# A graph layer with max pooling: first neighbours below node 127 picked by one-hot products instead of row gathers

## The chip, the cores and the metric

The kernel runs on one core of one Trainium2 chip. The metric is the device time of one execution in microseconds (us), the median of several. Its engines run side by side, each through its own list of instructions in order, and wait for each other by semaphores: TensorE (PE: matrix products, weight loads apart as PEld), VectorE (DVE), ScalarE (ACT), GpSimd (POOL: here it issues the gathers) and SyncE (SP: here it issues loads). SBUF is the working memory of 128 partitions, PSUM the memory into which TensorE writes, in 8 banks of 128x512 fp32.

## The reference

For each of 8 items there are x (1024 nodes of 128 features) and adj (1024x1024, 0 or 1). Each node takes its first 25 neighbours in order of index, the maximum of their features (and 0 if it has at most 25), and goes through one linear layer, a residual and a layer norm:

```python
scores = jnp.where(mask, pri, neg_inf)            # pri = -index
vals, idx = jax.lax.top_k(scores, 25)
feats = jnp.where((vals > neg_inf)[..., None], x[idx], neg_inf)
agg = feats.max(axis=2)
agg = jnp.where((degree <= 25)[..., None], jnp.maximum(agg, 0.0), agg)
out = relu(concat([x, agg]) @ W + b)
x = layernorm(x + out)
```

A node has 2 neighbours or so at high indices and some 60 at low ones, so most lists are short.

## The kernel before, in words

All is done item by item, 8 in all, in a pipeline: step n (`step` for TensorE and ScalarE, `step_of` for VectorE) works on four items at once. Item n + 2 gets its order of nodes, item n + 1 its lists of neighbours, item n's rows are gathered, and item n - 1 is finished. Steps 2 to 5 run in a loop, the others are written out; steps 6 and 7 are called late, since there is no item n + 2 any more.

- **Order of nodes.** VectorE (`make_mask`, two quarters of four) and ScalarE (`make_mask`, the other two) turn adj, transposed, into a bf16 mask. TensorE (`pack_bits`, L397) packs 8 neighbours into one number and counts them. VectorE sorts the nodes into classes by list length (`classify`), TensorE sums how many stand before each (`rank_nodes`, L407 to L415), and VectorE makes the permutation (`make_perm`: `picked` L830, then perm L840). TensorE reorders the packed bits by it (`sort_keys`, L441 and L442); ScalarE copies them out (`copy_keys`).
- **Lists.** The 1024 sorted nodes stand in 8 tiles of 128, longest lists first. Tile 0 is the head. VectorE finds the highest keys in eights (`top_eights`), expands them to node numbers and folds the list of the few long nodes into columns that shorter ones leave empty (`fold`, `share`), and writes the indices (`to_index`).
- **Gathers.** GpSimd issues one indirect DMA for each column of indices (`gather`, L340): 128 rows of 128 features. An item takes 36: 14 for the head, then 6, 5, 4, 2, 1, 1 and 3 for the tiles 1, 2, 3, 5, 6, 7 and 4. It waits for the index and, tile by tile, until VectorE has freed the rows of the item before (`free_rows`).
- **Maxima.** VectorE folds the head (`reduce_head`) and the other tiles (`reduce_tiles`: tiles 1 to 3 in step n, the late ones 4 to 7 at the start of step n + 1).
- **Back into order and on.** VectorE splits agg into three bf16 parts (`split_rest`, `split_low`); TensorE puts them back into the nodes' order by products with the transposed permutation perm_t (`turn_agg`, L468, 48 products of 512 columns), which ScalarE makes (`transpose_perm`); ScalarE copies the result (`copy_turned`, L608). TensorE makes the linear layer from x (`linear_self`, L482 and L484) and from agg (`linear_agg`, L490), VectorE the residual and the statistics (`layer_norm`, L1040 to L1048), ScalarE the root and the last scaling into y (`root`, `normalise`), from where it is stored.

If a list breaks the limits that the fold assumes, a spare path gathers 25 rows for each of the 8 tiles of that item.

The order on each engine is written out in `step` and `step_of`; no scheduler moves anything. The two places that matter here: TensorE runs pack_bits(n + 2), linear_self(n - 1), rank_nodes(n + 2), turn_agg(n - 1), spread_rank(n + 2), linear_agg(n - 1), sort_keys(n + 2). ScalarE runs its mask of n + 2, the copies of packed bits, normalise(n - 2), the eight pairs of perm_t with the two copies of the turned agg between them, rank rows, root(n - 1), copies of keys.

## Time and profile before

| what | us |
|---|---|
| median of 3 runs | 432.51 (431.1 to 433.1) |
| the profiled execution's own time | 432.61 |
| its span, first to last instruction | 430.9 |
| mean granted clock of TensorE | 0.755 |
| VectorE busy | 326.1 (76%), 1056 instructions |
| GpSimd busy | 297.2 (69%), 304 instructions |
| TensorE busy, products | 277.1 (64%), 2488 |
| ScalarE busy | 227.8 (53%), 280 |
| chain that ended last: GpSimd's gathers | 31% of the span |
| issue to landing, a gather and a store by ScalarE | 3.0 each |

The chain that ended last is followed back from the last instruction, each time to what released it. GpSimd's busy time counts only the 1.03 us of a gather; the time between two of them is put down to issue, so 69% is not idle third. A step is best read engine by engine in order of time. The granted clock has two levels, 0.50 (1.2 GHz) and 1.00 (2.4 GHz); what lies between is a mean.

### The profile page before, as it was taken

How to read it: one execution, taken by the hardware profiler on the slowest of the kernel's cores; microseconds unless marked ns; L12 is line 12 of the kernel's file. 1: busy time of each engine (PE TensorE's matmuls, PEld its weight loads, DVE VectorE, ACT ScalarE, POOL GpSimd, SP SyncE). 2: the span in 40 equal slices, each digit the busy share in tenths (PEclk: the TensorE clock that was granted, in tenths of full speed). 3: DMA queues.
4: the chain of work that ended last, by engine and by line, in shares of the span. 5: the costliest groups of instructions: out<-in, count | busy, mean ns of one | idle time of the engine just before them, and what ended most of it. 6: DMA issues, size and time to landing. Idle time of an engine off the chain costs nothing.

```text
span 430.9 us, 7440 instructions
## 1 busy us (share of the span) xinstructions
PE 277.1 (64%) x2488; PEld 188.2 (44%) x2488; DVE 326.1 (76%) x1056; ACT 227.8 (53%) x280; POOL 297.2 (69%) x304
## 2 busy tenths in 40 slices
PE   0674660899926995369907992699822943290991
PEld 0364450676823565245904682456610422150441
DVE  3498998889994999389868989499928793409745
ACT  1593579873958574983847793867440102010302
POOL 1017877788777777777777777777777777777720
PEclk9998595688975699559975897569955975596597
DMA  8989292177239712891237823142161215321411
GB/s 312 408 321 313 71 395 75 50 280 245 55 102 348 238 49 63 286 343 43 58 99 278 302 56 102 54 137 54 50 201 48 50 49 166 86 49 49 127 51 50
DMA packets 36312, 65.86 MB, mean 153 GB/s; under 512 B 5681, under 2 KB 22449, under 8 KB 36274
## 3 DMA queue, kind: packets, MB, share of 16 engines
q1 hardware_dynamic: 18994, 42.34, 27.0%
q0 software_dynamic: 9216, 18.89, 16.0%
q10 hardware_dynamic: 8064, 4.19, 3.3%
q8 instruction: 15, 0.25, 0.2%
q14 instruction: 23, 0.19, 0.2%
HBM read 61.20 MB, written 4.19 MB: 152 GB/s over the span
## 4 chain that ended last, share of the span: by engine, by line
DVE 37%; POOL 31%; issue 15%; PE 7%; DMA 6%; DVEq 1%; ACT 1%; POOLq 1%; SPq 0%; another core or an unknown queue 0%
POOL rows L340 31%; DVE perm L840 4%; DMA rows<-in_table,index 4%; DVE agg L722 3%; DVE head L722 3%; DMA raw<-in_adj_t 3%; PE bank L468 3%; DVE tops L857 2%; DVE mask L806 2%; DVE near L730 1%; DVE found L732 1%; DVE tops L730 1%; DVE high L822 1%; DVE keys_left L732 1%; PE bank L482 1%
## 5 line engine op out<-in xcount | busy, mean ns | idle before, releaser
L340 POOL DMA_INDIRECT rows<-in_table,index x288 | 295.3, 1025 | 115.3 <-issue 99.5
L468 PE MATMUL bank<-perm_t,agg 128*128 128x512 bf16 x128 | 51.4, 401 | 29.2 <-DVE lowest L1032 29.2
L441 PE MATMUL bank<-bits,perm 128*128 128x128 bf16 x512 | 61.2, 225 | 2.6 <-DVE perm L840 2.6
L442 PE MATMUL bank<-high,perm 128*128 128x128 bf16 x512 | 61.2, 221 | 0.0
L397 PE MATMUL bank<-pack,mask 128*128 128x17 bf16 x512 | 17.0, 174 | 62.0 <-DVE mask L806 51.9
L722 DVE TENSOR_REDUCE agg<-rows 128x128 f32<-128x384 f32 (+3 forms) x40 | 31.1, 805 | 33.6 <-DMA rows<-in_table,index 33.4
L598 ACT ACTIVATE distance<-rank_row,cst 128x1024 f16<-128x1024 f16 x48 | 54.7, 1139 | 3.1 <-ACT y L619 3.1
L608 ACT COPY agg_t<-bank 128x512 f32<-128x512 f32 x16 | 9.4, 586 | 82.3 <-PE bank L468 82.2
L441 PEld LDWEIGHTS bank<-bits,perm 128*128 128x128 bf16 x512 | 50.7, 99 | 4.8 <-issue 2.9
L602 ACT ACTIVATE perm_t<-distance 128x1024 bf16<-128x1024 f16 x48 | 50.7, 1057 | 1.5
L468 PE MATMUL bank<-perm_t,rest 128*128 128x512 bf16 x128 | 51.1, 399 | 0.0
L442 PEld LDWEIGHTS bank<-high,perm 128*128 128x128 bf16 x512 | 50.8, 99 | 0.1
L468 PE MATMUL bank<-perm_t,lowest 128*128 128x512 bf16 x128 | 50.7, 396 | 0.0
L482 PE MATMUL bank<-bias_row,ones_row 1*128 1x512 f32 x32 | 30.5, 1051 | 20.0 <-DVE z L1040 16.6
L397 PEld LDWEIGHTS bank<-pack,mask 128*128 128x128 bf16 x512 | 15.1, 101 | 63.9 <-DVE mask L806 44.6
L612 ACT ACTIVATE std<-mean_var,eps 128x4 f32<-128x4 f32 x16 | 4.8, 298 | 65.0 <-DVE mean_var L1048 65.0
L484 PEld LDWEIGHTS bank<-w_self,xt_in 128*128 128x128 f32 x128 | 27.1, 313 | 22.2 <-issue 22.2
L468 PEld LDWEIGHTS bank<-perm_t,agg 128*128 128x128 bf16 x128 | 13.1, 103 | 45.8 <-issue 32.8
L484 PE MATMUL bank<-w_self,xt_in 128*128 128x128 f32 x128 | 31.8, 426 | 0.0
L589 ACT ACTIVATE mask<-mask 128x2048 bf16<-128x2048 bf16 x16 | 30.6, 1910 | 0.5
L587 ACT ACTIVATE mask<-raw 128x2048 bf16<-128x2048 int32 x16 | 30.5, 1909 | 0.0
L619 ACT ACTIVATE y<-z,shift,inv_std 128x128 f32<-128x128 f32 x60 | 24.7, 486 | 10.4 <-DVE shift L1057 6.1
(100 smaller groups left out, 489.6 us busy)
## 6 DMA issues: line engine op xcount, KB each, us to landing
raw<-in_adj_t SPq DMA_DIRECT2D x32, 1024.0 KB, 9.7
rows<-in_table,index POOLq DMA_INDIRECT x288, 3.0
xt_in<-in_x_t SPq DMA_DIRECT2D x8, 512.0 KB
x_in<-in_x SPq DMA_DIRECT2D x8, 512.0 KB
out<-y ACTq DMA_DIRECT2D x15, 256.0 KB, 3.0
out<-y SPq DMA_DIRECT2D x1, 256.0 KB, 2.8
cst<-in_const ACTq DMA_DIRECT2D x1, 247.5 KB, 4.7
w_self<-in_w SPq DMA_DIRECT2D x1, 64.0 KB
```

What stands on the lines that cost most here:

```text
L340: pool.indirect_dma_start(dst, None, table, bass.IndirectOffsetOnAxis(ap=idx, axis=0)).then_inc(done, 16)
L397: last = nc.tensor.matmul(bits_ps(t // 3)[:, t % 3, j, :], mask[:, j, t * P:(t + 1) * P], pack[:, :], start=True, stop=True)
L441: nc.tensor.matmul(dst, weights, bits[:, t, :, 0:GB], start=(t == 0), stop=False)
L442: last = nc.tensor.matmul(dst, weights, high[:, t, :], start=False, stop=(t == T - 1))
L468: last = nc.tensor.matmul(aggt_ps[h][:, :], part, turned, start=(r == 0 and k == 0), stop=(complete and r == tiles[-1] and k == 2))
L482: nc.tensor.matmul(out_ps[h][:, :], ones_row[:, :], bias_row[:, :], start=True, stop=False)
L484: last = nc.tensor.matmul(dst, xt_in[:, t * P:(t + 1) * P], w_self[:, :], start=False, stop=False)
L587: nc.scalar.activation(quarter, raw[:, 2 * q:2 * q + 2, :], ACT.Sign).then_inc(s_sign, 1)
L589: nc.scalar.activation(quarter, quarter, ACT.Square).then_inc(s_mask[q], 1)
L598: nc.scalar.activation(distance[:, t % 2, :], rank_row[:, side, :], ACT.Abs, bias=cst[:, CONST["minus_node"][0] + t:CONST["minus_node"][0] ...
L602: nc.scalar.activation(perm_t[:, side, t, :], distance[:, t % 2, :], ACT.Relu, bias=1.0, scale=-1.0).then_inc(s_permt, 1)
L722: return v.tensor_reduce(dst, src.rearrange("p k c -> p c k"), AX.X, ALU.max)
```

## The change

Before packing, TensorE multiplies the first block of the mask (nodes 0 to 127) with a constant matrix `first`, which leaves 1 only at each node's first neighbour among nodes 0 to 126 (and a mark in row 127 where there is none); ScalarE turns that into a one-hot bf16 block `nearest` (`make_nearest`). Packing subtracts this neighbour from the bits, so lists are one shorter. The rows of the first neighbours are made on TensorE as products of `nearest` with the first 127 rows of x, split into three bf16 parts (`first_rows`, six products; the split is made once, in step 0, by `split_first_x` from a new input `x_first` loaded into z). ScalarE copies them into agg_t (`copy_first_rows`, in place of `copy_turned`), and VectorE takes the maximum with the turned agg out of PSUM (`merge_first_rows`). With shorter lists the tiles need 13, 5, 4, 3, 1, 1, 1 and 2 gathers, 30 for 36; the top-eight chains have three rounds for four; the head is folded in place; other nodes share gathers by way of a constant that masks partitions (`merge_host`). y is gone: ScalarE scales z in place, and the next layer norm waits for the store. The loops of TensorE, ScalarE and VectorE are written out as steps; GpSimd's and SyncE's stay loops.

```diff
+LEVELS = S - 1
+SLOTS = [LEVELS, 6, 4, 3, 3, 2, 1, 1]
+FULL = 6
+SIXTH = 6
+HEAD_COLUMNS = [7, 8, 10, 12, 13, 14]
+HEAD_ENDS = {6: 120, 7: 96, 8: 64, 13: 32}
+SHARED = {"first": (1, 2, 36), "head": (0, 4, 120), "last": (7, 5, 40)}
+STARTS = {host: a for _, host, a in SHARED.values()}
+ROTATE = [(P - STARTS.get(t, 0)) % P for t in range(T)]
+GATHERS = [FULL + len(HEAD_COLUMNS) + 1, 5, 4, 3, 2, 1, 1, 1]
 FIRST = [sum(GATHERS[:t]) for t in range(T + 1)]
...
+    first = np.where(p[:, None] == p[None, :], 1.0, np.where(p[:, None] < p[None, :], -2.0, 0.0))
+    first[:, NONE] = -1.0
+    first[NONE, NONE] = 0.0
+    put("first", first)
...
+                wait(pe, s_rank, n)
+                wait(pe, s_above, n)
+                wait(pe, s_aggt, 2 * (n - 3))
+                pe.wait_ge(s_mask[0], n + 1)
+                for h in range(2):
+                    nc.tensor.matmul(aggt_ps[h][:, :], first[:, :], mask[:, 0, h * HN:(h + 1) * HN],
+                                     start=True, stop=True).then_inc(s_first, 1)
                 wait(pe, s_row, n)
...
+                for j in range(1, T):
...
+                for t in range(T):
+                    if t % 4 == 0:
+                        pe.wait_ge(s_nearest, 2 * n + t // 4 + 1)
+                    nc.tensor.matmul(bits_ps(t // 3)[:, t % 3, 0, :], mask[:, 0, t * P:(t + 1) * P],
+                                     pack[:, :], start=True, stop=False)
+                    last = nc.tensor.matmul(bits_ps(t // 3)[:, t % 3, 0, :], nearest[:, n % 4, t * P:(t + 1) * P],
+                                            unpack[:, :], start=False, stop=True)
                 last.then_inc(s_packed, 1)
...
+            def first_rows(n):
+                pe.wait_ge(s_split, 1)
+                pe.wait_ge(s_keys, 3 * min(n + 3, B))
+                for h in range(2):
+                    for k in range(3):
+                        last = nc.tensor.matmul(banks[4 + h][:, :], first_x[:, k, n * C:(n + 1) * C],
+                                                nearest[:, n % 4, h * HN:(h + 1) * HN], start=(k == 0), stop=(k == 2))
+                    last.then_inc(s_picked, 1)
...
+                    first_rows(n - 1)
...
+            def make_nearest(n):
+                wait(act, s_picked, 2 * (n - 3))
+                for h in range(2):
+                    act.wait_ge(s_first, 2 * n + h + 1)
+                    nc.scalar.activation(nearest[:, n % 4, h * HN:(h + 1) * HN], aggt_ps[h][:, :], ACT.Relu,
+                                         bias=cst[:, CONST["none"][0]:CONST["none"][1]]).then_inc(s_nearest, 1)
...
-            def copy_turned(n, h):
-                act.wait_ge(s_turned, 2 * n + h + 1)
-                wait(act, s_lin, 2 * (n - 1) + h + 1)
-                nc.scalar.copy(agg_t[:, h * HN:(h + 1) * HN], aggt_ps[h][:, :]).then_inc(s_aggt, 1)
+            def copy_first_rows(n):
+                for h in range(2):
+                    act.wait_ge(s_picked, 2 * n + h + 1)
+                    wait(act, s_lin, 2 * (n - 1) + h + 1)
+                    nc.scalar.copy(agg_t[:, h * HN:(h + 1) * HN], banks[4 + h][:, :]).then_inc(s_picked_row, 1)
...
+                    make_nearest(n + 2)
                     copy_bits(n + 2)
-                if not (isinstance(n, int) and n < 2):
+                if not first:
+                    copy_first_rows(n - 1)
...
+            def split_first_x(step):
+                v.wait_ge(s_first_x, 16)
+                whole = z[:, :, :].rearrange("p t c -> p (t c)")
+                left = rest[:, :, :].rearrange("p t c -> p (t c)")
+                step(v.tensor_tensor(left, whole, upper(whole), ALU.subtract))
+                step(v.tensor_copy(first_x[:, 0, :], upper(whole)))
+                step.settle(step.done - 1)
+                step(v.tensor_copy(first_x[:, 1, :], upper(left)))
+                step(v.tensor_tensor(first_x[:, 2, :], left, upper(left), ALU.subtract))
+                step.settle()
+                v.sem_inc(s_split, 1)
...
+                seventh, f1, f2, f3, f4, f5, sixth = range(FULL, FULL + 7)
+                assert f4 - f1 == f5 - f2
+                both = head[:, 0:2, :]
+                step(v.tensor_tensor(both, rows[:, f1:f4 + 1:f4 - f1, :], rows[:, f2:f5 + 1:f5 - f2, :], ALU.max))
+                step(reduce_slots(agg[:, 0, :], rows[:, 0:FULL, :]))
                 step.settle(step.done - 1)
+                step(v.tensor_tensor(head[0:64, 0, :], head[0:64, 0, :], rows[0:64, f3, :], ALU.max))
+                step(v.tensor_tensor(head[64:128, 1, :], head[64:128, 1, :], rows[64:128, f3, :], ALU.max))
+                step(v.tensor_copy(keep[96:128, :], rows[96:128, sixth, :]))
+                step.settle(step.done - 1)
+                step(v.tensor_tensor(agg[0:120, 0, :], agg[0:120, 0, :], rows[0:120, sixth, :], ALU.max))
+                step(v.tensor_tensor(head[96:128, 1, :], head[96:128, 1, :], rows[96:128, seventh, :], ALU.max))
+                step.settle(step.done - 1)
+                step(v.tensor_tensor(agg[0:96, 0, :], agg[0:96, 0, :], rows[0:96, seventh, :], ALU.max))
+                step.settle(step.done - 1)
+                step(v.tensor_copy(head[0:64, 2:4, :], head[64:128, 0:2, :]))
+                step.settle()
                 v.sem_inc(s_free[0], 1)
-                step(reduce_slots(agg[32:64, 0, :], head[32:64, 0:3, :]))
-                step(reduce_slots(agg[0:32, 0, :], head[0:32, :, :]))
+                step(v.tensor_tensor(head[0:64, 0:2, :], head[0:64, 0:2, :], head[0:64, 2:4, :], ALU.max))
+                step.settle()
+                step(v.tensor_copy(head[0:32, 2, :], head[32:64, 1, :]))
+                step(v.tensor_tensor(agg[0:64, 0, :], agg[0:64, 0, :], head[0:64, 0, :], ALU.max))
+                step.settle(step.done - 1)
+                step(v.tensor_tensor(head[0:32, 1, :], head[0:32, 1, :], head[0:32, 2, :], ALU.max))
+                step.settle()
+                step(v.tensor_tensor(agg[0:32, 0, :], agg[0:32, 0, :], head[0:32, 1, :], ALU.max))
...
+            def merge_host(step, agg, t, row, start, parts=slice(0, P), other=None):
+                return step(v.scalar_tensor_tensor(out=agg[parts, t, :], in0=row[parts, :], scalar=const_of(f"from_{start}")[parts, :],
+                                                   in1=agg[parts, t, :] if other is None else other[parts, :],
+                                                   op0=ALU.min, op1=ALU.max))
...
-                wait(v, s_y, 2 * (n - 1) + h + 1)
+                wait(v, s_out[h], 16 * n)
...
+            def merge_first_rows(n):
+                for h in range(2):
+                    v.wait_ge(s_turned, 2 * n + h + 1)
+                    v.wait_ge(s_picked_row, 2 * n + h + 1)
+                    half = agg_t[:, h * HN:(h + 1) * HN]
+                    v.tensor_tensor(half, aggt_ps[h][:, :], half, ALU.max).then_inc(s_aggt, 1)
...
                         make_index(step, n + 1, 1 - side)
+                    merge_first_rows(n - 1)
                     reduce_head(step, n, side)
```

On TensorE in step 1, between the last quarter of the mask and the rank sums of item 3 (bank7 and bank2 take the linear layer of item 0), the kernel before has:

```order
L397 MATMUL bank0<-pack,mask 128x17 [waits mask_made_3]
...
L397 MATMUL bank2<-pack,mask 128x17 x2
L482 MATMUL bank7<-bias_row,ones_row 128x512 [waits x_t_loaded]
L484 MATMUL bank7<-w_self,xt_in 128x128 x4
L482 MATMUL bank2<-bias_row,ones_row 128x512 [waits bits_copied,x_t_loaded]
L484 MATMUL bank2<-w_self,xt_in 128x128 x4
L407 MATMUL bank3<-same,before 128x216 [waits rank_made,above_kept,classes_made]
```

And the changed kernel:

```order
L440 MATMUL bank1<-pack,mask 128x18 [waits first_neighbours_made]
L442 MATMUL bank1<-unpack,nearest 128x18
...
L452 MATMUL bank4<-nearest,first_x 128x512 [waits keys_copied,parts_of_first_x_made]
L452 MATMUL bank4<-nearest,first_x 128x512 x2
L452 MATMUL bank5<-nearest,first_x 128x512 x3
L538 MATMUL bank7<-bias_row,ones_row 128x512 [waits x_t_loaded]
L540 MATMUL bank7<-w_self,xt_in 128x128 x4
L538 MATMUL bank2<-bias_row,ones_row 128x512 [waits bits_copied,x_t_loaded]
L540 MATMUL bank2<-w_self,xt_in 128x128 x4
L462 MATMUL bank3<-same,before 128x224 [waits rank_made,above_kept,classes_made]
```

The last quarter is no longer what the pack ends with; the first block follows it, which waits for `nearest`, and six products of 512 columns (`first_x`) stand ahead of `linear_self`.

On VectorE in step 1, from the index of item 2 to the first layer norm of item 0, the kernel before has (spare path left out):

```order
L891 TENSOR_SCALAR index<-near,cst 128x94 [waits vector_steps]
...
L962 TENSOR_TENSOR head<-rows 128x128 [waits rows_gathered_0]
L722 TENSOR_REDUCE head<-rows 128x128
...
L974 COPY agg<-head 32x128
L722 TENSOR_REDUCE agg<-head 32x128 [waits vector_steps]
L722 TENSOR_REDUCE agg<-head 32x128
L1040 SCALAR_TENSOR_TENSOR z<-bank7,x_in 128x512 [waits linear_made,x_loaded]
```

And the changed kernel, from behind the spare path on:

```order
L1172 TENSOR_TENSOR agg_t<-bank6,agg_t 128x512 [waits rows_of_first_neighbours_copied,agg_turned]
L1172 TENSOR_TENSOR agg_t<-bank3,agg_t 128x512 [waits rows_of_first_neighbours_copied,agg_turned]
L1048 TENSOR_TENSOR head<-rows 128x256 [waits rows_gathered_0]
L779 TENSOR_REDUCE agg<-rows 128x128
L1051 TENSOR_TENSOR head<-head,rows 64x128 [waits vector_steps]
...
L1066 TENSOR_TENSOR agg<-agg,head 64x128
L1068 TENSOR_TENSOR head<-head 32x128 [waits vector_steps]
L1070 TENSOR_TENSOR agg<-agg,head 32x128 [waits vector_steps]
L1146 SCALAR_TENSOR_TENSOR z<-bank7,x_in 128x512 [waits linear_made,x_loaded]
```

Two instructions on 512 columns stand ahead of the head fold now, and they wait for `agg_turned` (TensorE's `turn_agg`).

On ScalarE in step 2, from the end of its mask on, the kernel before has:

```order
L589 ACTIVATE mask<-mask 128x2048 [waits signs_made]
L298 REGISTER_ALU [waits bits_packed]
L559 CAST bits<-bank0 128x408 [waits keys_sorted]
...
L606 REGISTER_ALU
L608 COPY agg_t<-bank6 128x512 [waits linear_made,agg_turned]
L598 ACTIVATE distance<-rank_row,cst 128x1024 [waits perm_t_made,agg_turned,rank_row_copied]
```

And the changed kernel:

```order
L652 ACTIVATE mask<-mask 128x2048 [waits signs_made]
L621 ACTIVATE nearest<-bank6,cst 128x512 [waits first_neighbours_summed,rows_of_first_neighbours_made]
L621 ACTIVATE nearest<-bank3,cst 128x512 [waits first_neighbours_summed]
L615 CAST bits<-bank0 128x432 [waits keys_sorted,bits_packed]
...
L672 COPY agg_t<-bank4 128x512 [waits linear_made,rows_of_first_neighbours_made]
L672 COPY agg_t<-bank5 128x512 [waits linear_made,rows_of_first_neighbours_made]
```

The two passes for `nearest` come between mask and packed bits, and the copies into agg_t have moved from among the perm_t pairs to ahead of them, and now wait for the first-neighbour products.

## Rows read from the trace of the kernel before

**Rows 1.** The page's groups: line, engine, operation, tiles, count | busy us, mean ns | idle before.
```profile
L340 POOL DMA_INDIRECT rows<-in_table,index x288 | 295.3, 1025 | 115.3 <-issue 99.5
```

**Rows 2.** GpSimd in order of time: start us, duration us, instruction, [idle before it, releaser].
```profile
30.53 1.09 POOL L340 DMA_INDIRECT rows<-in_table,index  x1 [27.88 <-issue]
...
130.28 0.94 POOL L340 DMA_INDIRECT rows<-in_table,index  x1 [0.30 <-issue]
...
366.64 0.94 POOL L340 DMA_INDIRECT rows<-in_table,index  x1 [0.30 <-issue]
...
412.29 0.94 POOL L340 DMA_INDIRECT rows<-in_table,index  x1 [0.30 <-issue]
```

**Rows 3.** VectorE in order of time, the steps of items 4 and 5.
```profile
242.50 0.38 DVE L830 TENSOR_TENSOR picked<-bank,same 128x216 f32<-128x216 f32 x1
...
252.38 0.32 DVE L962 TENSOR_TENSOR head<-rows 128x128 f32<-128x128 f32 x1 [0.54 <-issue]
...
259.73 0.67 DVE L1040 SCALAR_TENSOR_TENSOR z<-bank,x_in 128x512 f32<-128x512 f32 x1
...
261.63 2.34 DVE L722 TENSOR_REDUCE agg<-rows 128x128 f32<-128x768 f32 x2
...
264.32 0.69 DVE L1040 SCALAR_TENSOR_TENSOR z<-bank,x_in 128x512 f32<-128x512 f32 x1
...
265.96 0.38 DVE L1048 BATCH_NORM_AGGREGATE mean_var<-stats 128x2 f32<-128x6 f32 x4
...
274.73 0.93 DVE L722 TENSOR_REDUCE agg<-rows 128x128 f32<-128x384 f32 x2 [4.16 <-DMA rows<-in_table,index]
```

**Rows 4.** ScalarE in order of time, ends of step 1, and steps 4 and 5.
```profile
125.43 0.30 ACT L612 ACTIVATE std<-mean_var,eps 128x4 f32<-128x4 f32 x1 [4.32 <-DVE mean_var L1048]
...
246.07 0.59 ACT L608 COPY agg_t<-bank 128x512 f32<-128x512 f32 x1 [2.98 <-PE bank L468]
...
251.25 0.59 ACT L608 COPY agg_t<-bank 128x512 f32<-128x512 f32 x1 [0.33 <-PE bank L468]
...
273.21 1.91 ACT L589 ACTIVATE mask<-mask 128x2048 bf16<-128x2048 bf16 x1
```

**Rows 5.** TensorE in order of time, from the pack's end to the rank sums, step 5.
```profile
275.70 2.07 PE L482 MATMUL bank<-bias_row,ones_row 1*128 1x512 f32 x2
...
284.50 0.36 PE L407 MATMUL bank<-same,before 128*128 128x216 bf16 x1 [0.72 <-DVE above L819]
...
286.74 0.41 PE L415 MATMUL bank<-above,ones 128*128 128x27 bf16 x8
```

**Rows 6.** Windows: us, busy of each engine with counts, granted clock, DMA share, GB/s.
```profile
93.00:94.00 1.00, 1.00 (x8) 1.00 (x8) 1.00 (x7) 1.00 (x2) 0.92 (x1) 0.73 1.10 430
94.00:95.00 1.00, 1.00 (x3) 0.59 (x3) 1.00 (x8) 0.97 (x2) 0.77 (x1) 0.50 0.98 381
...
230.50:234.50 4.00, 4.00 (x14) 2.28 (x10) 2.59 (x17) 3.07 (x8) 3.03 (x4) 0.50 1.02 376
...
240.70:251.00 10.30, 10.30 (x54) 4.69 (x51) 10.00 (x40) 7.14 (x8) 7.99 (x8) 1.00 0.56 190
```

**Rows 7.** TensorE in order of time, `linear_self` in the late step 6.
```profile
307.58 1.12 PE L482 MATMUL bank<-bias_row,ones_row 1*128 1x512 f32 x2
...
308.63 1.16 PE L484 MATMUL bank<-w_self,xt_in 128*128 128x128 f32 x8
```

**Rows 8.** Groups with shapes kept apart, as in rows 1.
```profile
L608 ACT COPY agg_t<-bank 128x512 f32<-128x512 f32 x16 | 9.4, 586 | 82.3 <-PE bank L468 82.2
...
L722 DVE TENSOR_REDUCE agg<-rows 128x128 f32<-128x768 f32 x8 | 11.4, 1425 | 0.0
...
L999 DVE TENSOR_TENSOR agg<-agg,rows 64x128 f32<-64x128 f32 x16 | 4.7, 291 | 0.5
...
L1040 DVE SCALAR_TENSOR_TENSOR z<-bank,x_in 128x512 f32<-128x512 f32 x16 | 10.9, 680 | 5.2 <-PE bank L490 5.0
```

**Rows 9.** TensorE in order of time, `linear_self` of the last item.
```profile
398.32 2.04 PE L482 MATMUL bank<-bias_row,ones_row 1*128 1x512 f32 x2 [10.66 <-DVE z L1040]
```

More of the change, by code:

```diff
@@ L147, in constants, with gnn_kernel @@
     return c
-def gnn_kernel(nc, x, x_t, table, adj_t, w, bias, const, out):
+def gnn_kernel(nc, x, x_t, x_first, table, adj_t, w, bias, const, out):
     with ExitStack() as ctx:
@@ L362, in gathers @@
                         pool.sem_clear(s_free[t])
-                    if first and t == 1:
-                        pool.wait_ge(s_index, 3)
-                    columns = (list(range(FULL)) + list(range(FOLD, FOLD + NF)) if t == 0 else
-                               [column(t, k) for k in range(GATHERS[t])])
-                    for k, col in enumerate(columns):
+                    for k, col in enumerate(columns(t)):
                         if first and t == 0 and k == FULL:
                             pool.wait_ge(s_index, 2)
+                        if first and t == 0 and k == GATHERS[0] - 1:
+                            pool.wait_ge(s_index, 3)
                         gather(rows[:, FIRST[t] + k, :], index[:, side, col:col + 1], s_rows[t])
@@ L663, in _ @@
             copy_keys(0, sort_groups(0)[1:])
+            make_nearest(1)
             copy_bits(1)
@@ L669, in _ @@
             step(1, 1)
-            with act.Fori(1, B // 2 - 1) as pair:
-                for side in range(2):
-                    step(2 * pair + side, side)
+            for n in range(2, B - 2):
+                step(n, n % 2)
             step(B - 2, 0, late=True)
             step(B - 1, 1, late=True)
-            for g, tiles in enumerate(LAST):
-                if g in (0, len(LAST) - 1):
-                    normalise(B - 2, 0 if g == 0 else 1)
+            copy_first_rows(B - 1)
             for h in range(2):
-                copy_turned(B - 1, h)
+                normalise(B - 2, h)
             for h in range(2):
@@ L710, in _ @@
             setup = Steps()
-            for dst, name in ((pack, "pack"), (before, "before"), (base, "base"), (power, "power")):
+            for dst, name in ((pack, "pack"), (first, "first"), (unpack, "unpack"), (before, "before"), (base, "base"),
+                              (power, "power")):
                 setup(v.tensor_copy(dst[:, :], const_of(name)))
@@ L738, in top_eights @@
                         step.settle(made)
-                assert not others
+                for work in others:
+                    step.settle()
+                    step(work())
             def expand(step, a, b):
@@ L967, in reduce_head @@
-                made = step(reduce_slots(head[:, 1, :], rows[:, r0:r1, :]))
-                step.settle(made - 1)
-                step(v.tensor_tensor(agg[THIRD, 0, :], head[THIRD, 0, :], last[THIRD, :], ALU.max))
-                for i in range(1, 4):
-                    step(v.tensor_copy(head[0:32, 3 + i, :], head[32 * i:32 * i + 32, 3, :]))
-                step.settle(made)
-                step(v.tensor_copy(head[0:64, 2, :], head[64:128, 1, :]))
-                step(v.tensor_copy(agg[96:128, 0, :], head[96:128, 0, :]))
@@ L996, in reduce_tiles @@
-                for t, (host, slot, a, b) in LAST_SLOT.items():
-                    if max(t, host) in tiles and SLOTS[t] > 1:
-                        step.settle(made.get(t))
-                        step(v.tensor_tensor(agg[a:b, t, :], agg[a:b, t, :], rows[a:b, FIRST[host] + slot, :], ALU.max))
+                    if whole > 2:
+                        made = step(reduce_slots(agg[:, t, :], src))
+                    elif whole == 2:
+                        made = step(v.tensor_tensor(agg[:, t, :], src[:, 0, :], src[:, 1, :], ALU.max))
+                    else:
+                        made = step(v.tensor_copy(agg[:, t, :], src[:, 0, :]))
@@ L1086, in step_of @@
                     classify(step, n + 2)
+                if first:
+                    split_first_x(step)
                 if not first:
@@ L1119, in _ @@
             make_perm(step, 1)
-            step_of(step, 0, 0, first=True)
-            step_of(step, 1, 1)
-            step.end()
-            with v.Fori(1, B // 2 - 1) as pair:
-                step = Steps()
-                for side in range(2):
-                    step_of(step, 2 * pair + side, side)
-                step.end()
-            step = Steps()
-            step_of(step, B - 2, 0, late=True)
-            step_of(step, B - 1, 1, late=True, last=True)
+            for n in range(B):
+                step_of(step, n, n % 2, late=n >= B - 2, last=n == B - 1)
+                if n % 2:
+                    step.end()
+                    step = Steps()
             for g, tiles in enumerate(LAST):
```

267 lines of the change are left out of this document (146 added, 121 removed).

## The prediction

> **What bounds the kernel now.** I read the page first for the chain of waits, then the instructions of GpSimd in order of time, then VectorE's, ScalarE's and TensorE's in one step of the steady part, and last the table by windows for TensorE's clock. Times in us.
>
> The reader should see first that GpSimd never stops. It issues 288 row gathers of 1.03 on average [rows 1], the first at 30.53 and the last at 412.29 [rows 2], with 0.3 between two of them throughout. That is 382.7 in all, 1.33 a gather. Item 2 begins at 130.28 and item 7 at 366.64 [rows 2], so an item takes (366.64 − 130.28) / 5 = 47.3. In the same part VectorE stands idle for 4.16 until the last rows have landed [rows 3]. So gathers set the period, and VectorE follows.
>
> But a second loop lies close behind. Call E the end of the second half's layer-norm statistics in a step: 265.96 + 0.38 = 266.34 [rows 3]. ScalarE waits for E (its root), copies keys, and makes half of the next item's mask until 273.21 + 1.91 = 275.12, 8.8 after E [rows 4]. TensorE packs the last quarter and begins `linear_self` at 275.70; the rank sums run from 284.50 to 286.74 + 0.41 = 287.15 [rows 5], 20.8 after E. From there VectorE's selection, head fold and layer norms lead to the next E. VectorE's first instruction on the rank sums, `picked`, starts at 242.50 in that step and E follows 23.8 later [rows 3]; 0.7 of the 20.8 was a wait for VectorE. So the loop closes in 20.1 + 23.8 = 43.9 at the shortest, only 3.4 under the 47.3. What matters is what the change does to this loop, more than what it does to GpSimd.
>
> **GpSimd.** 36 gathers an item become 30, 48 fewer in all. At 1.33 each that is 63.8. If nothing else bound, the profiled time of 432.6 (span 430.9 and 1.7 around it; the median shown is 432.5) would fall to 369. This is the floor. An item would take 30 × 45.65 / 35 = 39.1, by the 35 starts of the last item [rows 2].
>
> **The loop after the change, piece by piece, from E.**
> - ScalarE's root, keys and mask as before: 8.8.
> - New: `make_nearest`, two 128x512 passes out of PSUM, stands behind the mask in ScalarE's queue. Its nearest row is the copy of agg_t out of PSUM, 0.586 [rows 8]; two make 1.1. TensorE's first-block products wait for it: 0.5 for the tail of the pack against 0.6 now (the quarter is packed meanwhile).
> - New: `first_rows`, six products of 512 columns, stands in TensorE's queue ahead of `linear_self`. Between ScalarE's copies of the two halves of a turned item, at 246.07 and 251.25 [rows 4], TensorE runs 24 bf16 products of 512 columns at full clock, 0.216 each: a column a cycle. Six take 1.3 at 2.4 GHz and 2.6 at 1.2.
> - `linear_self` as now: 284.50 − 275.70 less a wait of 0.7 is 8.1 at the granted clock of 0.50 [rows 5, 6]. In a late step, at full clock, one half took 1.12 + 1.16 = 2.3 [rows 7], so both 4.5.
> - Rank sums 2.6 at 1.2 GHz [rows 5], 1.3 at 2.4.
> - `turn_agg`: 48 such products, 10.4 at full clock [rows 6]. So far only ScalarE waited for this. New: VectorE waits for it, since `merge_first_rows` stands between the index and the head fold. VectorE comes there about 9.0 after the rank sums (9.9 now, 242.50 to 252.38 [rows 3], less one round of the top-eight chain and two small copies), so the second merge starts at 10.4: the new wait is 0.7, and behind it stand head fold, layer norms and reductions.
> - The second merge, 128x512 out of PSUM: 0.68 by the z instruction [rows 8]. Bounds: 0.59 (ScalarE's copy) and 1.4 (twice the z); I take 0.7, its nearest row.
> - Head fold: 252.38 to 259.73, 7.35 now [rows 3]. It becomes one six-slot reduction of 1.43 [rows 8] and thirteen small instructions at about 0.3 (the 64-partition maximum is 0.29 [rows 8]), two of them twice as wide: 5.4. Bounds 5 and 6.
> - Layer norm of the first half 1.9 and of the second 2.0 [rows 3] as now; tiles 1 and 2 between them, 2.69 now, 2.5 with one slot less in each and one small instruction more.
>
> The sum is 8.8 + 1.1 + 0.5 + 10.4 + 0.7 + 5.4 + 1.9 + 2.5 + 2.0 = 33.3, and the TensorE stage beside it: 2.6 + 8.1 + 2.6 = 13.3 at 1.2 GHz, 1.3 + 4.5 + 1.3 = 7.1 at 2.4. The loop is 46.6 or 40.4 by TensorE's clock. Both are longer than the 39.1 of the gathers, so the bound moves from GpSimd to this loop, and VectorE will wait for rank sums instead of rows.
>
> **Which clock.** In the shown windows the clock is 0.50 during `linear_self` (230.5 to 234.5, TensorE busy throughout) and 1.00 in `turn_agg` (240.7 to 251) [rows 6]. In step 1 `linear_self` follows directly on the sorting products, and the clock fell in its middle, to a mean of 0.73 in the microsecond from 93 and 0.50 in the next, with TensorE busy throughout both [rows 6]. So these fp32 products neither raise nor hold the clock in this trace; the bf16 rank and turning products do. `first_rows` puts 2.6 of dense bf16 work ahead of `linear_self`: that may raise the clock for part of it, or not. I take the middle, 43.5 a step. The Trainium skill (TensorE: Matmul & The Clock Gate, "Part 1: The HAM clock gate") says that half rate is the default and that sustained activity of the array releases it. By that rule alone a stage that is busy throughout would run at full clock and a step would take the 40.4; the rows just named speak against it.
>
> **The other edits.** ScalarE: its two copies move to an earlier place and two passes come in; at 53% of the span (the table above), 28.5 an item, it stays far under 43 with 1.1 more. z in place of y: the next layer norm waits for the store of the item before; ScalarE issues that ahead of its eight perm_t pairs, the layer norm comes at the end of the step, and what ScalarE does between covers a store. Uncovered, its landing (3.0 in the page's DMA issues) would stand in the loop. One more instruction in `classify` and one in the limits (0.2 each) lie in VectorE's wait for rank sums. The loops of TensorE, ScalarE and VectorE are written out: no gain counted, though VectorE's idle at the loop's turn goes. Counted over the inputs, no list breaks a limit, so the spare path (200 gathers an item) isn't entered.
>
> **The whole.** In step 1 E is at about 125.4 (the root starts at 125.43) [rows 4]. Up to there VectorE is nearly full: it saves two head folds (3.9) and one round of each list for two items (some 4), and gains the split of `x_first`, four passes over 1024 columns (up to 1.4 each by twice the z): 122.5, between 119 and 126. Four steps follow: 122.5 + 4 × 43.5 = 296.5. Item 6's gathers start when the head's rows come free, which is 1.7 before the fold's end and so 1.7 + 1.9 + 2.5 + 2.0 = 8.1 before that E: 288.4. Items 6 and 7 have no mask to make and run at GpSimd's pace: item 7 starts at 288.4 + 39.1 = 327.5. From item 7's start to the end is 430.9 − 366.64 = 64.3 now. It rests on TensorE, which begins `linear_self` at 398.32 [rows 9] after the head fold and the first z; one gather less (1.25) and a shorter fold (1.9) go, a wait for the merge (0.8) comes: 62. End of span 389.5, time 391.
>
> **Rivals.**
> 1. The clock stays at 1.2 GHz through `first_rows` and `linear_self` in every step: 122.5 + 4 × 46.6 + 31 + 62 + 1.7 = 403.6. For it: fp32 work never raised it. Against: dense bf16 stands ahead of it now. Chance 0.25.
> 2. The clock is full there, or the gathers still bind: 122.5 + 4 × 40.4 + 94.7 = 379, at best the floor of 369. For it: the new dense products. Against: the fall inside step 1. Chance 0.18.
> 3. Slower than before: the clock is down in `turn_agg` too. VectorE now waits for it, so each step pays its 10.4 again: 46.6 + 10.4 = 57, and 122.5 + 228 + 94.7 = 445. It decides from a step of 54 (122.5 + 4 × 54 + 94.7 = 433). Against: full clock in the window of `turn_agg`, whose work hasn't changed. Chance 0.04.
> 4. Something unseen stalls (waits between engines grown by 3 to 5 a step, instruction fetch of the written-out loops): 412 to 430. Chance 0.06.
>
> **How the numbers follow.** The forecast, clock partly up, has 0.47 and spans 384 to 398. With rivals 1 and 2 and the bounds of the prologue (3 either way) and of the merge (0.7 × 4), the range is 376 to 410. Within 0.5% of before is what a measurement can't tell from no change. Faster by more: 0.93; within: 0.02; slower: 0.05.
>
> **What would show it.** Right: gathers of 30 an item with gaps at an item's start; VectorE idle before `picked` <- TensorE's rank sums, and a short wait of the first-row merge for `turn_agg`; steps of 43 to 44; a head fold of 5.4. Wrong: GpSimd still without gaps and steps near 39 (the loop is shorter than I think); steps over 47 with the clock down in `turn_agg` (rival 3); ScalarE without idle time (its round is longer than 37).

## The result, and the profile after

The kernel after the change takes 406.18 (median of 4 runs, 405.37 to 407.98) against 431.81 of the kernel before beside it (4 runs): a ratio of 0.941, 95% interval 0.937 to 0.945. The forecast was 391, the range 376 to 410; rival 1, the clock at 1.2 GHz throughout `first_rows` and `linear_self`, had 403.6. The profiled execution has a span of 404.1.

The page after: busy times, the chain that ended last, and the gathers' group, which answers to [rows 1].

```profile
PE 296.2 (73%) x2616; PEld 193.8 (48%) x2616; DVE 298.3 (74%) x1013; ACT 236.5 (59%) x296; POOL 258.1 (64%) x256
...
PE 46%; DVE 30%; ACT 11%; issue 9%; DMA 3%; SPq 0%; DVEq 0%; ACTq 0%
...
L373 POOL DMA_INDIRECT rows<-in_table,index x240 | 256.1, 1067 | 121.2 <-issue 86.5
```

240 gathers instead of 288, and the chain of the end is no longer GpSimd's but TensorE's and VectorE's. GpSimd in order of time, as [rows 2] (start, duration, instruction, idle before it):

```profile
160.52 0.94 POOL L373 DMA_INDIRECT rows<-in_table,index  x1 [3.99 <-DVEq L1062]
...
206.10 0.94 POOL L373 DMA_INDIRECT rows<-in_table,index  x1 [5.54 <-DVEq L1062]
...
252.64 0.94 POOL L373 DMA_INDIRECT rows<-in_table,index  x1 [6.53 <-DVEq L1062]
...
298.24 0.94 POOL L373 DMA_INDIRECT rows<-in_table,index  x1 [5.52 <-DVEq L1062]
...
339.76 0.94 POOL L373 DMA_INDIRECT rows<-in_table,index  x1 [0.30 <-issue]
```

These are the first gathers of items 3 to 7. Before items 3 to 6 GpSimd now waits 4.0 to 6.5 for VectorE to free the head's rows. Now one step of the loop, from the end of the statistics (167.31) to the next one (212.89). ScalarE, as [rows 4]:

```profile
167.34 0.30 ACT L676 ACTIVATE std<-mean_var,eps 128x4 f32<-128x4 f32 x1 [3.73 <-DVE mean_var L1154]
...
174.18 1.91 ACT L652 ACTIVATE mask<-mask 128x2048 bf16<-128x2048 bf16 x1
176.00 1.25 ACT L621 ACTIVATE nearest<-bank,cst 128x512 bf16<-128x512 f32 x2
```

TensorE, as [rows 5]:

```profile
177.53 2.72 PE L452 MATMUL bank<-nearest,first_x 128*128 128x512 bf16 x6
180.18 2.07 PE L538 MATMUL bank<-bias_row,ones_row 1*128 1x512 f32 x2
182.18 2.08 PE L540 MATMUL bank<-w_self,xt_in 128*128 128x128 f32 x8
...
188.06 0.39 PE L462 MATMUL bank<-same,before 128*128 128x224 bf16 x1
```

And VectorE, as [rows 3]:

```profile
190.43 0.39 DVE L918 TENSOR_TENSOR picked<-bank,same 128x224 f32<-128x224 f32 x1 [5.85 <-PE bank L470]
...
200.73 0.69 DVE L1172 TENSOR_TENSOR agg_t<-bank,agg_t 128x512 f32<-128x512 f32 x1 [1.07 <-PE bank L524]
201.34 0.41 DVE L1048 TENSOR_TENSOR head<-rows 128x256 f32<-128x256 f32 x1
...
206.87 0.67 DVE L1146 SCALAR_TENSOR_TENSOR z<-bank,x_in 128x512 f32<-128x512 f32 x1
...
212.51 0.38 DVE L1154 BATCH_NORM_AGGREGATE mean_var<-stats 128x2 f32<-128x6 f32 x4
```

VectorE's wait for rows in the steps has become one of 5.85 for the rank sums (5.9 to 6.3 in the four steps), and a short one of 1.07 for `turn_agg`. TensorE's clock by windows, as [rows 6] (stretch, busy with count, granted clock, DMA share, GB/s; TensorE's products alone):

```profile
180.00:184.00 4.00, 4.00 (x11) 0.50 0.96 319
184.00:188.00 4.00, 4.00 (x12) 0.50 0.85 280
188.00:190.00 2.00, 2.00 (x20) 0.63 0.71 166
...
191.00:200.00 9.00, 9.00 (x43) 1.00 0.24 75
```

TensorE is busy throughout `linear_self`, at 1.2 GHz; the clock rises only in the rank sums. `first_rows` ahead of it runs at 1.2 GHz too: its six products take 2.72, which take 1.46 at full clock (a row of the added dense products below).

### The profile page after: what moved, and what is told of

Its sections match the earlier page's. It is cut to its first block, busy times and chain, and to the rows that moved or that the text cites. A ratio compares the mean times of both kernels' runs of the same rounds, so it can differ in the third digit from the quotient of the medians.

```text
span 404.1 us, 7455 instructions
## 1 busy us (share of the span) xinstructions
PE 296.2 (73%) x2616; PEld 193.8 (48%) x2616; DVE 298.3 (74%) x1013; ACT 236.5 (59%) x296; POOL 258.1 (64%) x256
## 4 chain that ended last, share of the span: by engine, by line
PE 46%; DVE 30%; ACT 11%; issue 9%; DMA 3%; SPq 0%; DVEq 0%; ACTq 0%
PE bank L524 22%; PE bank L540 7%; PE bank L538 7%; ACT mask L650 6%; DVE agg L779 5%; PE bank L452 4%; DVE stats L1151 3%; DMA raw<-in_adj_t 3%; DVE z L1146 2%; ACT keys L638 2%; ACT nearest L621 2%; DVE perm_t L1036 2%; PE bank L467 1%; DVE mean_var L1154 1%; DVE tops L948 1%
## 5 line engine op out<-in xcount | busy, mean ns | idle before, releaser
L373 POOL DMA_INDIRECT rows<-in_table,index x240 | 256.1, 1067 | 121.2 <-issue 86.5
L497 PE MATMUL bank<-bits,perm 128*128 128x128 bf16 x512 | 58.2, 219 | 2.6 <-DVE perm L928 2.5
L498 PE MATMUL bank<-high,perm 128*128 128x128 bf16 x512 | 58.2, 219 | 0.0
L1172 DVE TENSOR_TENSOR agg_t<-bank,agg_t 128x512 f32<-128x512 f32 x16 | 11.0, 692 | 32.6 <-PE bank L524 30.9
L779 DVE TENSOR_REDUCE agg<-rows 128x128 f32<-128x384 f32 (+2 forms) x32 | 30.3, 968 | 0.2 <-DVE agg L1074 0.2
L435 PE MATMUL bank<-pack,mask 128*128 128x18 bf16 x448 | 15.0, 174 | 20.7 <-ACT mask L652 16.5
L425 PE MATMUL bank<-mask,first 128*128 128x512 bf16 x16 | 6.8, 522 | 29.9 <-DVE mask L876 29.9
L928 DVE TENSOR_SCALAR perm<-count,rank 128x1024 bf16<-128x1024 f16 (+2 forms) x72 | 27.1, 449 | 0.0
L682 ACT ACTIVATE z<-z,shift,inv_std 128x128 f32<-128x128 f32 x60 | 24.7, 484 | 3.2 <-ACT z L682 3.2
```

The costliest lines, as they stand in the source:

```text
L373: pool.indirect_dma_start(dst, None, table, bass.IndirectOffsetOnAxis(ap=idx, axis=0)).then_inc(done, 16)
L497: nc.tensor.matmul(dst, weights, bits[:, t, :, 0:GB], start=(t == 0), stop=False)
L498: last = nc.tensor.matmul(dst, weights, high[:, t, :], start=False, stop=(t == T - 1))
L779: return v.tensor_reduce(dst, src.rearrange("p k c -> p c k"), AX.X, ALU.max)
L928: ins = v.tensor_scalar(perm[:, t, a:b], count[:, a:b], rank[:, t:t + 1], None, ALU.is_equal)
```

## The experiments

Ratios are to the kernel before. Steps are read from the starts of items' first gathers, or from the ends of statistics.

**What sets the step.** First, `linear_self` out of the loop:

```diff
                 if not first:
                     first_rows(n - 1)
-                    for h in range(2):
-                        linear_self(n - 1, h, newest)
+                    if late:
+                        for h in range(2):
+                            linear_self(n - 1, h, newest)
...
                     spread_rank(n + 2)
                 if not first:
+                    if not late:
+                        for h in range(2):
+                            linear_self(n - 1, h, newest)
                     for h in range(2):
                         linear_agg(n - 1, h)
```

> In steps 1 to 5 linear_self stands behind turn_agg and spread_rank instead of ahead of the rank sums. Theory A (the loop through TensorE's stage ahead of the rank sums, at 1.2 GHz, sets the step): the 8.1 of linear_self goes out of the loop; VectorE's wait before picked (5.85 in step 3) goes to about 0, then its own work and GpSimd are next; linear_self runs after turn_agg, at full clock 4.5, hidden by the head fold of 5.5. A gather costs 40.0 / 30 = 1.33, so a step can't fall under about 40.3: steps of 40.3 to 41 for 46.05, 4 or 5 of them: 404.1 - 4 x 5.4 = 382, between 379 and 387. Theory B (GpSimd's gathers still set the step; the gaps before items 3 to 6 are only a side effect): 404, no change. Theory C (linear_self only changes place in the same chain, since linear_agg and the layer norm must wait for it): 404 to 410.

Measured: 384.43, ratio 0.889 (0.885 to 0.893), span 382.0, inside A's 379 to 387. VectorE's list of waits has no `picked` any more, and GpSimd waits nowhere over 0.5 between those gathers: items 3 to 6 start at 156.43, 197.19, 237.95 and 278.61, 40.7 apart. Two of these starts, where the kernel after had gaps:

```profile
156.43 0.94 POOL L373 DMA_INDIRECT rows<-in_table,index  x1 [0.31 <-issue]
...
278.61 0.94 POOL L373 DMA_INDIRECT rows<-in_table,index  x1 [0.30 <-issue]
```

B and C fall. Second, ScalarE's masks ahead of its roots:

```diff
-                if n >= 2 and not late:
-                    make_mask(n + 2)
...
                     copy_ranks(n + 2, side)
+                if 1 <= n < B - 3:
+                    make_mask(n + 3)
                 if not first:
                     for h in range(2):
                         root(n - 1, h)
```

> ScalarE makes its two quarters of the next item's mask ahead of the two roots instead of after the copies of keys; TensorE's order is unchanged. Theory A: the loop loses the 7.6 of mask behind the end of statistics; TensorE's last quarter of packing then waits for VectorE's two quarters and nearest (about 172.5 for 177.5 in step 3), so first_rows starts 5 earlier and picked 4.4 earlier: steps of 41.6 for 46.05, 404.1 - 4 x 4.4 = 386, between 382 and 392. Theory B (gathers bind): 404. Theory C (ScalarE is not in the loop, only beside it): 404, or a little above since the first root is later.

Measured: 383.10, 0.886 (0.884 to 0.888), inside A's 382 to 392 and three under its middle. The trace shows something that A had not counted. TensorE in that run, the same step:

```profile
168.25 2.72 PE L452 MATMUL bank<-nearest,first_x 128*128 128x512 bf16 x6
170.90 1.41 PE L538 MATMUL bank<-bias_row,ones_row 1*128 1x512 f32 x2
172.24 1.16 PE L540 MATMUL bank<-w_self,xt_in 128*128 128x128 f32 x8
```

Packing now runs straight into `first_rows`, without the idle 3.15 that lay in it before, and the clock rises at the start of `linear_self`. It rises about there in three of the four steps; in the first of them it stays at 0.50 to the end (2.07 and 2.08 again). Items start 41.1 apart here, so gathers set this pace too, and how much of the three is the clock's isn't shown. Third, can gathers be added free of charge?

```diff
+                if 2 <= n <= 5:
+                    wait(pool, s_extra, 48 * (n - 2))
+                    for k in range(3):
+                        gather(extra[:, k, :], index_x[:, k:k + 1], s_extra)
...
-            with pool.Fori(1, B // 2) as pair:
-                gathers(2 * pair, 0)
-                gathers(2 * pair + 1, 1)
+            for n in range(2, B):
+                gathers(n, n % 2)
...
```

> GpSimd issues three more gathers, whose rows nobody reads, at the end of each of items 2 to 5 (its loop over pairs of items is written out for that). Theory A: GpSimd has gaps of 3.99, 5.54, 6.53 and 5.52 before items 3 to 6, and three gathers (4.0) fit into them: 404, at most 406; the gaps shrink to between 0.3 and 2.5. Theory B (GpSimd binds): 4 x 4.0 more, 420.

Measured: 406.42, 0.939 (0.934 to 0.944), the time of the kernel after. Twelve more gathers went into the gaps. GpSimd at the starts of items 4 to 6:

```profile
206.66 0.95 POOL L376 DMA_INDIRECT rows<-in_table,index  x1 [1.77 <-DVEq L1070]
...
253.20 0.95 POOL L376 DMA_INDIRECT rows<-in_table,index  x1 [2.81 <-DVEq L1070]
...
298.78 0.94 POOL L376 DMA_INDIRECT rows<-in_table,index  x1 [0.64 <-issue]
```

Last, the edit of the first experiment on the kernel before.

> The kernel before the change, with linear_self behind turn_agg and spread_rank in steps 1 to 5 as in the run of the same name on the kernel after. Theory A (gathers set the step of 47.3 there, the loop through TensorE is 43.9): nothing to gain, 432, at best 430. Theory B (taking 8 off TensorE's stage helps whatever binds): 410 to 415.

Measured: 430.83, 1.000 (0.998 to 1.002): nothing, as A said. VectorE's largest wait, of the kernel before and of this one (total, times, longest):

```profile
DVE agg L722 <- DMA rows<-in_table,index: 33.4, 10, 7.3
```

```profile
DVE agg L725 <- DMA rows<-in_table,index: 32.4, 10, 9.5
```

There VectorE waits for rows, with and without the edit. The same 8 are worth nothing before the change and 22 after it.

**The clock.** Dense products that nobody reads, in TensorE's idle time while it packs (with a wait until the keys are copied out of the bank that they write):

```diff
                 for j in range(1, T):
+                    if n >= 4 and j in (4, 6):
+                        pe.wait_ge(s_keys, 3 * n)
+                        keep_warm({4: 2, 6: 7}[j], banks[4])
```

> TensorE gets nine dense products of 512 columns whose result nobody reads (2 while it waits for the third quarter of the mask, 7 while it waits for the fourth) in steps 2 to 5; nothing else is changed. Theory A, the granted clock is what keeps the stage long, and it rises when TensorE has been busy with 16-bit products for some microseconds: first_rows at 1.00 takes 1.4 for 2.7, linear_self starts at 1.00 and, as in step 1, falls back in its middle: 5 to 6.5 for 8.1; steps of 42 to 44 for 46.05, total 392 to 398. If linear_self held the clock: 4.5, total 388. Theory B: the clock falls in linear_self whatever stood ahead of it, and at once: only first_rows gains, 1.3 a step, total 399. Theory C (the stage isn't in the loop): 404.

Measured: 386.55, 0.895 (0.890 to 0.900), better than A's 392 to 398 and near the 388 that it gave for a clock held through `linear_self`. The same stage as above:

```profile
171.87 1.46 PE L455 MATMUL bank<-nearest,first_x 128*128 128x512 bf16 x6
173.26 1.12 PE L541 MATMUL bank<-bias_row,ones_row 1*128 1x512 f32 x2
174.31 1.16 PE L543 MATMUL bank<-w_self,xt_in 128*128 128x128 f32 x8
175.40 1.12 PE L541 MATMUL bank<-bias_row,ones_row 1*128 1x512 f32 x2
176.45 1.16 PE L543 MATMUL bank<-w_self,xt_in 128*128 128x128 f32 x8
177.44 0.26 PE L465 MATMUL bank<-same,before 128*128 128x224 bf16 x1
```

`linear_self` takes 4.2 for 7.9, at full clock to its end here; in three other steps its last group fell back (1.58, 1.97 and 2.08 for 1.16). So the fp32 products do keep the clock for a while, against the reading in the prediction that they don't hold it. That raised the question which of them lets it fall. About half of `linear_self`'s time goes into two products that use one row of the array (1*128 in the rows above), with which the bias is added; each fp32 product stands as two records in these rows (x2 for one, x8 for four). So they were left out:

```diff
-                nc.tensor.matmul(out_ps[h][:, :], ones_row[:, :], bias_row[:, :], start=True, stop=False)
                 for t, dst in out_tiles(h):
-                    last = nc.tensor.matmul(dst, xt_in[:, t * P:(t + 1) * P], w_self[:, :], start=False, stop=False)
+                    last = nc.tensor.matmul(dst, xt_in[:, t * P:(t + 1) * P], w_self[:, :], start=(t == 4 * h), stop=False)
```

> The two bias products of linear_self (2.07 each for 1x512 fp32 by one row of ones, half of its 7.9) are left out, and with them the bias. Theory A (TensorE's fp32 products as such leave the clock at 0.50): the x products stay at 2.08 a half, the stage is 4.0 shorter, steps of 42.1 for 46.05, 406 - 4 x 4 = 390, between 388 and 394. Theory B (it is the bias products, which use one of the array's 128 rows, that keep the clock down): the x products rise to 1.16 in the second half, 1 us more a step, 386.

Measured: 382.89, 0.886 (0.884 to 0.889), below both theories: the eight products with x (x16 in the trace) take 1.99 to 3.09 in the steps, where they took some 4 at the low clock. Then products of the same length over 128 rows:

```diff
-        ones_row = sb("ones_row", [1, P], F32)
+        ones_row = sb("ones_row", [P, P], F32)
...
-        bias_row = sb("bias_row", [1, 4 * C], F32)
+        bias_row = sb("bias_row", [P, 4 * C], F32)
...
-            sp.dma_start(bias_row[:, :], bias).then_inc(s_weights, 16)
             load_adj(2)
+            sp.wait_ge(s_ready, 2)
+            sp.dma_start(bias_row[0:1, :], bias).then_inc(s_weights, 16)
...
+            setup(v.memset(bias_row[:, :], 0.0))
```

> The two bias products of linear_self use all 128 rows (ones times a tile whose first row is the bias and whose others are zero); their length is the same. Theory A (fp32 as such leaves the clock at 0.50): 2.07 each as before, steps of 46, total 406. Theory B (one-row products kept the clock down): the clock rises within linear_self, which falls from 7.9 to between 4.5 and 6.5, steps of 42.7 to 44.7, total 393 to 401.

Measured: 382.68, 0.885 (0.883 to 0.887). TensorE, the same stage in the same order:

```profile
172.60 2.72 PE L453 MATMUL bank<-nearest,first_x 128*128 128x512 bf16 x6
175.11 1.92 PE L539 MATMUL bank<-bias_row,ones_row 128*128 128x512 f32 x2
176.82 1.10 PE L541 MATMUL bank<-w_self,xt_in 128*128 128x128 f32 x8
177.75 1.02 PE L539 MATMUL bank<-bias_row,ones_row 128*128 128x512 f32 x2
178.61 1.05 PE L541 MATMUL bank<-w_self,xt_in 128*128 128x128 f32 x8
179.50 0.26 PE L463 MATMUL bank<-same,before 128*128 128x224 bf16 x1
```

The idle time ahead is as in the kernel after, `first_rows` still runs at 0.50, and the clock rises about the end of the first bias product (1.92, then 1.02 for the second): 4.4 for 7.9, and 4.2 to 4.7 in the four steps. In none of the twelve such steps of the kernel after and of the runs with the extra gathers and with the head folded first, which keep this stage, does it rise. Theory A falls: not fp32 as such, but products over one row held the clock down. The total is 10 under B's range: steps are 41.3 on the mean by the ends of statistics, shorter than B said, and what follows the last of them is 4.3 shorter as well. The fall inside step 1 [rows 6] is gone too. By itself this decides little, as it is also absent in the runs with the mask early and with dense products, which keep the one-row products (1.16 in both). The last group of `linear_self` there, after the change and in this run:

```profile
94.32 2.08 PE L540 MATMUL bank<-w_self,xt_in 128*128 128x128 f32 x8
```

```profile
94.25 1.05 PE L541 MATMUL bank<-w_self,xt_in 128*128 128x128 f32 x8
```

**The tail.** In the last step alone, the head ahead of the maximum:

```diff
+                    if not last:
+                        merge_first_rows(n - 1)
                     reduce_head(step, n, side)
+                    if last:
+                        merge_first_rows(n - 1)
```

> In the last step alone VectorE folds the head before it takes the maximum with the turned agg; nothing else is changed. Theory A (in the tail the fold of item 7's head waits for turn_agg of item 6, not for its rows: it starts 23.1 after the item's first gather, 362.81, though its thirteen gathers were issued by 355.8 and land about 2 later; before the change it started 20.2 after with fourteen): the fold starts about 358 and is over when the maximum can be taken, perm_t, the layer norm and linear_self of item 7 come about 4.1 earlier, total 402. Theory B (the last rows set the end): 406, no change.

Measured: 402.42, 0.935 (0.930 to 0.939). VectorE after the change, and in this run:

```profile
357.02 0.69 DVE L1172 TENSOR_TENSOR agg_t<-bank,agg_t 128x512 f32<-128x512 f32 x1 [7.15 <-PE bank L524]
362.20 0.69 DVE L1172 TENSOR_TENSOR agg_t<-bank,agg_t 128x512 f32<-128x512 f32 x1 [4.49 <-PE bank L524]
362.81 0.42 DVE L1048 TENSOR_TENSOR head<-rows 128x256 f32<-128x256 f32 x1
```

```profile
357.21 0.43 DVE L1048 TENSOR_TENSOR head<-rows 128x256 f32<-128x256 f32 x1 [7.14 <-PE bank L524]
...
362.69 1.27 DVE L1172 TENSOR_TENSOR agg_t<-bank,agg_t 128x512 f32<-128x512 f32 x2
```

The fold moves into the wait for `turn_agg`. Its own wait of 7.14 is put down to TensorE by the row, but in the code the fold waits, besides its rows, only for `turn_agg` of item 5, long done; its thirteenth gather was issued by 354.7, and gathers land 2.4 after their issue there, so it starts about when its rows are in. From item 7's first gather (338.71) to the end of the span (398.9) is 60.2 for 64.3: the 4.1 of A (3.8 by the medians).

**Combinations**: the first and the tail's edit together; a third edit with them; and the tail's two with the bias over 128 rows. The third edit gives item 7's linear layer other banks (and moves the products that nobody reads ahead of the last `turn_agg` to another bank, with a wait for the copies of first rows):

```diff
+        def out_bank(n, h):
+            return banks[h] if n == B - 1 else out_ps[h]
...
```

> linear_self behind turn_agg in steps 1 to 5, and the head folded first in the last step. Theory A (two separate limits, steps and tail): the gains add, 384.4 - 4.1 = 380. Theory B (with the steps at the pace of the gathers, the last rows set the end of the tail too): 384.

> As the run with two edits, and item 7's linear layer goes into two banks of its own, so that linear_self of item 7 no longer waits for the layer norm of item 6 (6.9 of waiting in the trace after the change). Theory A: the last products of turn_agg then follow the last rows (landing about 2 after the last gather) by about 6, so the end comes 1 to 2 earlier than with two edits: 378 to 379. Theory B (TensorE's remaining 10.4 of turn_agg is the tail): 380.

> The bias products over 128 rows, the head folded first in the last step, and item 7's linear layer in banks of its own; TensorE's order in steps 1 to 5 is that of the kernel after the change. Theory A (with the clock up, the gathers set the steps at 40.8 an item and the tail from item 7's first gather is about 59 to 60 whatever TensorE does, since the last gather is issued 40 after it and about 18 of reductions, turn_agg, linear layer and layer norm follow): 30.7 + 7 x 41.2 + 59 = 378 of span, 380 in all. Theory B (the tail's waits for TensorE still count on top of the clock): 59.9 - 4 = 56, 376.

Measured: 383.06 (ratio 0.888, 0.884 to 0.891), 381.46 (0.884, 0.882 to 0.886) and 383.71 (0.889, 0.886 to 0.892). The tail's edit adds 1.4 to the 384.43, not 4.1: nearer to B. The third edit adds 1.6, the size that A gave, but the total is above both theories. For either step alone the intervals overlap widely; only the two together, 3.0, are probably a gain (379.4 to 382.0 for 382.2 to 385.2). The last of the three runs is above both theories as well, and no faster than the bias over 128 rows alone. Its tail from item 7's first gather is 60.6 (382.4 − 321.79) with TensorE's clock up, as A said, but that gather comes at 321.79, not at 319; the last gather starts at 361.93, 20.5 before the end. So whatever shortens TensorE's stage in the steps ends at 381.5 to 386.6, where gathers set the pace again: items 2 to 6 take 40.4 to 41.1 each on the mean of a run, and GpSimd waits for VectorE at the start of an item for 1.0 at most. The fastest, 381.46, is 6% under the kernel after; the bias over 128 rows alone gives 382.68, and their intervals overlap.

## Why the prediction was right or wrong

- **The bound moves from GpSimd to the loop: right.** Gaps before items 3 to 6, the wait before `picked`, the extra gathers that cost nothing, and an edit that gives nothing before and 22 after show it.
- **The pieces of the loop: each within 0.4, with the TensorE stage taken at 1.2 GHz.** By the rows above: root, keys and mask 8.7 (8.8 predicted); nearest 1.25 (1.1); tail of the pack 0.3 (0.5); `first_rows` 2.65 (2.6 at 1.2 GHz); `linear_self` 7.9 (8.1); rank sums 2.4 (2.6); `turn_agg` to the second maximum 10.3 (10.4); maximum 0.6 (0.7); head fold 5.5 (5.4); the rest, two layer norms and tiles 1 and 2, 6.0 (6.4).
- **"Which clock" was the step that failed.** I took the middle, 43.5. Steps measured 46.5, 45.6, 46.5 and 45.6, mean 46.05 (between the root's starts at 120.85 and 305.05): rival 1 with its 46.6. Four steps make 4 × 2.55 = 10.2 of the 14.6 by which the span is longer than the 389.5 forecast. The middle rested on the 2.6 of dense bf16 work in `first_rows`, which was to raise the clock for part of `linear_self`. It did not: the clock was 0.50 through both and rose in the rank sums. It was up there with less idle time ahead of that work: in three of four steps where the mask is made early, and in all four with dense products added. The other reading, that fp32 products neither raise nor hold the clock, pointed to rival 1 and so to the measured step, but for a wrong reason. It came from two windows and overlooked the column 1*128, which said that half of the work there used one row; over 128 rows the same fp32 work raises the clock and holds it. Rival 1's 403.6 is near in part by luck: its prologue and steps were 3.9 too long, what follows them 6.0 too short. The Trainium skill (TensorE: Matmul & The Clock Gate, "Part 1: The HAM clock gate"), weighed in the prediction, says that sustained activity opens the gate. TensorE of the kernel after is busy for all 8.0 of the two windows at 0.50, so this trace does not agree if busy time is taken for activity; that of the run with 128-row products, where the clock rises in the same place, does.
- **The pace of the gathers was mis-sized.** The 39.1 an item scaled the last item before, 45.65 for 35 starts, by the number of gathers. Item 6 took 339.76 − 298.24 = 41.5, and the runs that gathers bind 40.4 to 41.1 an item: 2.4 of the error. A gather and the issue behind it take 1.25 when nothing disturbs, 37.4 for 30; the rest is long gathers, and it does not shrink with their number: over 0.945 each, items 2 to 6 lose 2.3 an item before the change and 3.2 after it, item 6 after it 4.1. Rival 2's price of 379 for a full clock became 382.7 in the run that came nearest to it.
- **The start of item 6** came 6.8 ahead of the end of statistics (305.05 − 298.24), not 8.1: 1.3.
- **The tail was mis-sized by 2.3:** 64.3 for 62. The wait for the maximum there is not 0.8 but 7.15 and 4.49, since `turn_agg` of item 6 starts late, and the head fold stood behind it; folding first takes 4.1 off the tail.
- **The prologue** was 120.85 for 122.5, 1.65 the other way. Together: 10.2 + 2.4 + 1.3 + 2.3 − 1.65 = 14.55.
- **Rival 3, slower: wrong**, as its chance said: `turn_agg` ran at 1.00. No unseen stall (rival 4) appears either.

Open: why single gathers take up to 3.9 instead of 0.94. The trace of the kernel after shows where they lie: of its 42 gathers over 1.1, 38 run beside one of VectorE's wide passes (mask, high, perm, perm_t, the split of agg; 896 to 2048 columns), and of the 193 up to 1.0 only 9 do. The longest in the late steps, and the pass beside it:

```profile
334.28 3.92 POOL L373 DMA_INDIRECT rows<-in_table,index  x1 [0.30 <-issue]
```

```profile
334.84 3.24 DVE L1036 TENSOR_SCALAR perm_t<-rank_row,cst 128x1024 bf16<-128x1024 f16 x8
```

No run takes these passes away, so that they are the cause is not shown; beside the passes for perm in the step above, gathers took only 1.25 and 1.27.

## What to carry to other kernels

When work leaves the engine that sets the pace, sum up the next loop piece by piece first: here its pieces came out within 0.4 each, once the clock was known, and the loop cut the gain from 64 to 26. Where a piece depends on the granted clock, look at the shapes of the products in that stretch, rows of the array included, before taking a middle value; a step that is busy in the trace can be at either level. The same edit tried on both kernels tells which loop binds in each.

## What was not expected of the hardware

- A bias added by products over one row (two of 1x512 fp32, 2.07 each at the low clock) cost more than their own time: with them the clock stayed at 0.50 through 7.9 of unbroken work, entered at 0.50; over 128 rows, same length and result, it rose early in it, and the kernel fell from 406.2 to 382.7.
- Once up, the clock held through 3.2 to 4.2 of that same work with one-row products, in four steps of the run with added dense products, and fell only about its last group, if at all.
- Fewer gathers were each slower, 1.067 on the mean for 1.025, and the long ones lie beside wide passes of VectorE.
